# Dividing attention's value parts by the row sums before adding them

### Which function is being tuned?

```python
# 16 sequences of 128 tokens, width 256, 32 query heads of 8, 8 key/value groups
x = x + attention(layernorm(x), ctx, ctx)       # below
x = x + ffn(layernorm(x))                       # 4 shared units + 16 experts, top 4

qh = (q @ Wq.T) ...                             # [16, 32, 128, 8]
score = einsum('bhqd,bhkd->bhqk', qh, kh) / sqrt(8)
attn = softmax(score)                           # row sums divide the values' sum
out = einsum('bhqk,bhkd->bhqd', attn, vh)
return out @ Wfc.T + bfc
```

### Which lines change?

`combine` no longer adds the three value parts out of PSUM and then multiplies the sum with the reciprocals. It multiplies all 24 columns of each head by the reciprocal, out of PSUM, into a wider `osum` in SBUF, and then adds the three parts from there into `O`. The multiplication reads `rden`, so it waits for the reciprocal through a new semaphore, `den_made`; the signal that `psO` has been read moves from the addition to the multiplication.

```diff
-            osum = sb("osum", [P, HEADS // 2, HD], f32, att)
+            osum = sb("osum", [P, HEADS // 2, 3 * HD], f32, att)
...
                 dve.wait_ge(pv_done, PAIRS * b + 2 * half + 2)
                 wait(dve, half_made, 2 * b + half)
-                dve.reciprocal(rden[:], psO[:, :, 3 * HD])
-                dve.tensor_reduce(osum[:], psO[:, :, 0:3 * HD].rearrange("p h (s d) -> p h d s", s=3), AX, ALU.add)\
+
+                parts = psO[:, :, 0:3 * HD]
+                dve.reciprocal(rden[:], psO[:, :, 3 * HD]).then_inc(den_made, 1)
+                dve.wait_ge(den_made, 2 * b + half + 1)
+                dve.tensor_tensor(osum[:], parts, rden[:].unsqueeze(2).broadcast_to([P, HEADS // 2, 3 * HD]), ALU.mult)\
                    .then_inc(o_read, 1)
                 dve.wait_ge(o_read, 2 * b + half + 1)
                 if half == 0:
                     wait(dve, oT_psum, b)
-                dve.tensor_tensor(O[:, half * P:(half + 1) * P].rearrange("p (h d) -> p h d", d=HD), osum[:],
-                                  rden[:].unsqueeze(2).broadcast_to([P, HEADS // 2, HD]), ALU.mult)\
-                   .then_inc(half_made, 1)
+                dve.tensor_reduce(O[:, half * P:(half + 1) * P].rearrange("p (h d) -> p h d", d=HD),
+                                  osum[:].rearrange("p h (s d) -> p h d s", s=3), AX, ALU.add).then_inc(half_made, 1)
```

More of the change, by code:

```diff
@@ L196, in build @@
         last_plo_made = sem("last_plo_made")
-        pv_done, o_read, half_made = sem("pv_done"), sem("o_read"), sem("half_made")
+        pv_done, den_made, o_read, half_made = sem("pv_done"), sem("den_made"), sem("o_read"), sem("half_made")
         oT_psum, oT_made, fc_done, x1_made = sem("oT_psum"), sem("oT_made"), sem("fc_done"), sem("x1_made")
```

### What does the profiler show before the change?

The page is one execution under the profiler, slowest core; times in us unless marked ns, Lnnn a source line. Parts: engine busy times, 40 slices in busy tenths (PEclk is TensorE's granted clock), DMA queues, the critical chain, the costliest instruction groups (busy, mean ns, idle before and its releaser), DMA issues.

```text
span 592.8 us, 9612 instructions
## 1 busy us (share of the span) xinstructions
PE 534.0 (90%) x3104; PEld 402.1 (68%) x3104; DVE 381.6 (64%) x733; ACT 283.7 (48%) x403; POOL 204.6 (35%) x128
## 2 busy tenths in 40 slices
PE   4977669899899869996899999999999999999995
PEld 2544336666666557675678888888888888888884
DVE  5887738999999968856965545545355454354553
ACT  2644359889889873735343333233322322323221
POOL 8554259999999960434430000000000000000000
PEclk9988768999999976997989999999999999999999
DMA  8755432122121000165263203122012212022111
GB/s 294 239 170 198 155 99 62 45 69 61 42 69 35 3 2 0 54 140 150 83 127 78 55 4 94 64 71 57 33 56 67 69 55 71 0 88 68 56 35 35
DMA packets 38458, 46.76 MB, mean 79 GB/s; under 512 B 3936, under 2 KB 24800, under 8 KB 38432
## 3 DMA queue, kind: packets, MB, share of 16 engines
q1 hardware_dynamic: 36016, 38.04, 21.7%
q0 software_dynamic: 1600, 7.87, 4.1%
q10 hardware_dynamic: 816, 0.52, 0.3%
HBM read 36.06 MB, written 8.52 MB: 75 GB/s over the span
## 4 chain that ended last, share of the span: by engine, by line
PE 62%; DVE 20%; issue 7%; DMA 5%; ACT 2%; SPq 2%; DVEq 1%; POOL 0%; ACTq 0%
PE psY L1168 16%; PE psH L1148 16%; PE psG L1148 16%; DVE mx L636 6%; PE psST L1028 3%; PE psS L947 3%; DVE osum L730 2%; PE psK L959 2%; DMA raw<-in_W 2%; DVE glo L795 1%; DMA qs<-mrow 1%; SPq L294 1%; DMA xres<-in_x 1%; PE psQ L972 1%; DVE V L679 1%
## 5 line engine op out<-in xcount | busy, mean ns | idle before, releaser
L598 POOL TENSOR_TENSOR plo<-p,phi 128x1024 f16<-128x1024 f32 x63 | 134.1, 2149 | 23.8 <-ACT p L451 22.9
L472 ACT ACTIVATE ghi<-h 128x512 fp32r<-128x512 f32 x80 | 50.4, 630 | 139.5 <-DVE h L790 113.1
L1168 PE MATMUL psY<-ghi,W 128*128 128x512 f32 x320 | 101.2, 398 | 7.9 <-DVE glo L795 7.9
L1148 PE MATMUL psH<-x2hi,W 128*128 (+1 forms) x320 | 100.7, 396 | 0.0
L1148 PE MATMUL psG<-x2hi,W 128*128 (+1 forms) x320 | 98.6, 389 | 0.0
L787 DVE TENSOR_TENSOR h<-h,psG 128x512 f32<-128x512 f32 x64 | 44.0, 688 | 82.2 <-PE psG L1148 73.6
L795 DVE TENSOR_TENSOR glo<-h,ghi 128x512 fp32r<-128x512 f32 x80 | 61.9, 773 | 47.1 <-ACT ghi L472 47.0
L636 DVE TENSOR_REDUCE mx<-psS 128x4 f32<-128x512 f32 x128 | 83.4, 684 | 12.2 <-PE psS L947 12.1
L467 ACT ACTIVATE h<-psH 128x512 f32<-128x512 f32 x80 | 47.8, 598 | 79.1 <-PE psH L1148 55.9
L449 ACT ACTIVATE phi<-psST 128x1024 f16<-128x1024 f32 x64 | 65.7, 1026 | 24.0 <-PE psST L1028 23.2
L1168 PEld LDWEIGHTS psY<-ghi,W 128*128 128x128 f32 x320 | 59.9, 190 | 22.7 <-DVE glo L795 10.7
(11 more groups left out here) (140 smaller groups left out, 660.6 us busy)
## 6 DMA issues: line engine op xcount, KB each, us to landing
shares<-share_scratch SPq DMA_DIRECT2D x64, 256.0 KB, 3.2
raw<-in_W POOLq DMA_DIRECT2D x20, 384.0 KB, 3.4
q_scratch<-qhl SPq DMA_DIRECT2D x24, 256.0 KB, 2.5
qs<-q_scratch SPq DMA_DIRECT2D x32, 192.0 KB, 3.0
cT<-in_ctxT SPq DMA_DIRECT2D x4, 512.0 KB, 10.9
xres<-in_x SPq DMA_DIRECT2D x4, 512.0 KB, 10.6
out<-xres SPq DMA_DIRECT2D x4, 512.0 KB, 3.0
ks<-kst SPq DMA_DIRECT2D x64, 24.0 KB
```

Source lines behind the costliest of these rows:

```text
L472: act.activation(ghi[u % GR][:], h[u % 2][:], ACT.Copy).then_inc(ghi_made, 1)
L598: pool.tensor_tensor(plo[r][:], p32[r][:], phi[r][:], ALU.subtract).then_inc(plo_made, 1)
L1148: ins = mm(to, ws, xv[:, k, bass.ds(c * CH, CH)], start=i == 0, stop=i == 3 * KC - 1)
L1168: ins = mm(psY[m][:], Wu[u][:, wp, at:at + P], gs[u % GR][:], start=u == 0 and i == 0, stop=u == UNITS - 1 and i == 2)
```

### What were the times without the change?

| what | value |
|---|---|
| median of three executions | 593.29 us |
| the profiled execution's own time | 594.56 us |
| its span in the profile | 592.8 us |
| PE / DVE / ACT / POOL busy, whole span | 534.0 / 381.6 / 283.7 / 204.6 us |
| PE / DVE / ACT / POOL busy in 120 to 200 us (attention, 9 batches) | 72.50 / 75.90 / 71.57 / 76.97 of 80 us |
| POOL `plo` (L598), mean of 63 | 2149 ns |
| DVE `maximum` (L636), mean of 128 | 684 ns |
| PE idle ahead of `psO` for `osum` (L730), 120 to 200 us | 3.4 us in 9 waits |

### Did it help?

Change in run time: +0.69%.

| | before | after |
|---|---|---|
| median of 22 executions each | 592.19 us | 595.85 us |
| lowest to highest | 588.44 to 595.3 us | 593.38 to 599.28 us |
| span of the profiled execution | 592.8 us | 594.3 us |
| mean granted clock of the profiled execution | 0.949 | 0.952 |

The ratio after to before is 1.0069, with a 95% interval of 1.0048 to 1.0089: slower by 0.7%, 4 us (the two medians lie 3.7 us apart). The forecast was 593.0 us, no change.

The account below looks back on a forecast made before the run. All engines were taken as nearly full in attention, with GpSimd's subtractions leaving 0.3 us a batch. Halves unchanged, 1.3 us lost to the later `psO` release and 1.3 us gained at attention's end: about zero, 593.0 us, range 588.5 to 597.0 us.

Parts of the forecast that it names:

- How much the attention stage could gain: Attention stage, 120 to 200 us: all engines nearly full, GpSimd's four subtractions of 2.15 us leave 0.3 us of 8.9 us.
- That the product stretches because of GpSimd: Product into `O`, both operands in SBUF: 0.36 us alone, 0.98 us at worst, 678 ns mean, taken for waiting on GpSimd.
- a sum out of SBUF and a product with one operand in PSUM do not: VectorE: a sum over one SBUF operand (417 ns) and a product with one PSUM operand (406 ns) do not stretch.
- nothing won in the mean: A half on VectorE: 0.28 + 0.59 + 0.43 = 1.30 us after, against 0.16 + 0.52 + 0.62 = 1.30 us before.
- The wide multiplication: New VectorE multiplication over 384 columns out of PSUM in `combine`: should take about 0.55 us.
- The addition: New VectorE addition out of SBUF in `combine`: 0.48 us, like the one from PSUM before.
- The stretch: Product into `O` before the change: counted at 0.62 us in each half, with its mean time.
- The later release of `psO`: TensorE waits for `psO` once a batch: up to 0.19 us x 14 batches = 2.7 us lost, 1.3 us counted.
- The product of 2.21 us at the end of attention: End of attention, on the chain of waits: an addition of 0.48 us replaces it; of 1.7 us, 1.3 us counted as gain.
- The strongest way to a slower kernel: Every batch: full later release plus addition waiting for GpSimd, 11 us, so 604 us; slower by over 1% had chance 0.08.

### Why was the prediction wrong?

The cause of the outcome: the change trades a wait that yields for work that does not. A half is 16 heads of one batch, and a batch has two. Reciprocal, wide multiplication and addition hold VectorE for 2.77 us a batch, every batch. The narrow operations need only 0.89 + 0.99 = 1.88 us when nothing stops them, as shown with the reciprocals kept in PSUM. In the kernel before they took 2.53 us, because the product into `O` was held up until GpSimd's running subtraction ended. So about 0.9 us of work a batch was added and 0.65 us of wait taken away. The rest of the batch period was 6.32 us before and 6.29 us after, so the period followed the halves, from 8.85 to 9.07 us, x 14 = 3.1 us of the measured 4 us.

1. How much the attention stage could gain. The prediction saw GpSimd's four subtractions of 2.15 us in a period of 8.9 us and took 0.3 us as all that could be won. With the reciprocals written to an unused column of `psO`, so that the contention was gone and nothing wider, the period fell to 8.44 us, so 0.4 us was there and the kernel took 589.14 us, ratio 0.9915. The step was nearly right in size, and right that GpSimd is the floor.

2. That the product stretches because of GpSimd, and that a sum out of SBUF and a product with one operand in PSUM do not. Right: the product took 291 to 2207 ns before, and all 29 products that began beside a running subtraction ended 0.14 to 0.15 us behind it; the addition after took 593 to 615 ns. The Trainium skill, page "SBUF — State Buffer", section "Who interferes with whom", says the same: a VectorE instruction with two SBUF inputs contends with a GpSimd instruction that reads SBUF, the port pair that they share is locked exclusively, and a `tensor_reduce` never contends on this chip. The trace agrees, down to the 2.21 us of the product that met a subtraction just begun.

3. That a half costs VectorE 1.30 us before and after, so "nothing won in the mean". This is the step that failed: the addition was undersized, and the work before was priced a little too high. After, a half takes 1.38 and 1.39 us in the mean. The wide multiplication was right (estimated 0.55, measured 0.56 us). The addition was taken over from the one out of PSUM, 0.48 us and 0.43 us from start to start, and took 0.60 us and 0.52 us. Most of that difference is not the memory: made to wait for its reciprocal, the addition out of PSUM took 0.56 us too. Why a wait for the operation just ahead costs this much, no run shows. Before, a half took 1.27 us in the mean, not 1.30 us; the mean of 678 ns for the product came from a stretch that includes the end of attention with its 2.21 us. With the measured sizes the same sum gives 2.77 - 2.53 = 0.24 us a batch, x 14 = 3.4 us, most of the result.

4. The stretch was priced as a cost with a fixed size. It is a wait that shrinks when work is put ahead of it. This did not make the miss, as the change removes the whole stretch; but by it smaller changes would be forecast wrong. With only the wait for the reciprocal added (0.12 us a half) the kernel took 592.47 us, no change; with a small operation of 0.2 us added to each half the period grew by 0.15 us instead of 0.4 us; with the change in one half only it took 593.55 us and 592.85 us, no change. Only with both halves changed is no wait left to take up the added work.

5. The later release of `psO`, counted at 1.3 of at most 2.7 us. No run shows this loss in the change: outside the two halves the period did not grow (6.32 us before, 6.29 us after), though `psO` was released 0.18 us later. Delayed further by about 0.6 us, the release raised the period by 0.13 us, so it costs something only beyond what the change does.

6. The product of 2.21 us at the end of attention, from which 1.3 us were to come back. No run isolates that gain. From the last copy of a maxima's row to VectorE's own subtraction it was 13.89 us before and 11.96 us after, but the granted clock there was 0.85 before and 1.00 after. With the release delayed still further, and with the change in second halves only, where the clock was 0.87 and 0.86, it was 13.05 us, and 12.21 us at 0.95 with the old operations and only the wait for the reciprocal added. So most of the difference goes with the clock, and at most about 0.8 us is left for the long product, in an execution that has one: how long it gets depends on the instant at which a subtraction has begun (2.21 us in one kernel, 1.94 us with the change in first halves only, at most 1.20 us in the others).

7. The strongest way to a slower kernel was named with the addition waiting for GpSimd as well, and 604 us. It did not wait. The slower outcome came by plain length instead.

The periods account for 3.1 us of the measured 4 us, inside its interval of 2.8 to 5.3 us, but they come from one execution of each kernel; what the rest is, if there is one, stays open. At a mean clock of exactly 0.952 in both kernels the medians still differ by 3.4 us, which speaks against the clock as the source.

### What carries over to other kernels?

An operation that stretches under contention is a wait, not work: ask what it would take with the other engine idle, and what the rest of its program adds up to then. Removing a wait by longer operations pays only if they add less than the wait, and it can be checked by adding a little work ahead of the wait and seeing whether the period moves. Here the same contention went away by moving 16 columns of one operand to PSUM, with no operation longer, for -0.85% instead of +0.7%.

### What did the runs show of the hardware?

- A VectorE product with both operands in SBUF, started 0.07 us after a GpSimd subtraction of 2.13 us, took 2.21 us instead of 0.29 us, and ended 0.15 us behind it. All 29 products of the kernel before that started beside a running subtraction ended 0.14 to 0.15 us behind it. The same product with one operand in PSUM took 286 to 290 ns in all 32 cases, 30 of them beside a running subtraction.
- The sum of three parts out of PSUM (384 columns to 128) took 0.48 us straight behind an independent operation and 0.56 us behind a wait for the one ahead; out of SBUF, behind such a wait, 0.60 us.
- GpSimd's subtractions follow each other every 2.11 us when nothing holds them, though each is shown with a mean of 2.15 us: back to back they overlap a little.
